# Self-attention with queries and values laid out by the host, weighing ahead of turning, and the first norm divided among three engines

**Trace summary.** The page is one execution under the profiler, slowest core; times in us unless marked ns, Lnnn a source line. Parts: engine busy times, 40 slices in busy tenths (PEclk is TensorE's granted clock), DMA queues, the critical chain, the costliest instruction groups (busy, mean ns, idle before and its releaser), DMA issues.

```text
span 526.2 us, 8125 instructions
## 1 busy us (share of the span) xinstructions
PE 369.7 (70%) x3089; PEld 270.0 (51%) x3089; DVE 309.2 (59%) x958; ACT 188.6 (36%) x312; POOL 187.3 (36%) x213
## 2 busy tenths in 40 slices
PE   1797798899756999986128949981356647897682
PEld 0465466576524666675014735761344636783552
DVE  6756878777765778775940000010688789765315
ACT  0343444433565555531014313420363423123322
POOL 5221313532433322020467565754353112620003
PEclk9887989799977999995557978997587655689687
DMA  8992000000000000001001011111400000000002
GB/s 267 421 383 70 1 1 2 1 3 1 1 1 0 2 1 2 2 26 56 0 25 56 30 50 41 46 40 61 134 2 1 0 1 1 0 2 0 1 0 81
DMA packets 17718, 23.88 MB, mean 45 GB/s; under 512 B 2320, under 2 KB 13712, under 8 KB 17040
## 3 DMA queue, kind: packets, MB, share of 16 engines
q1 hardware_dynamic: 15632, 19.16, 10.4%
q0 software_dynamic: 2048, 4.20, 2.6%
HBM read 17.06 MB, written 6.29 MB: 44 GB/s over the span
## 4 chain that ended last, share of the span: by engine, by line
PE 41%; DVE 23%; ACT 10%; another core or an unknown queue 8%; issue 6%; POOL 5%; DMA 2%; SPq 0%; DVEq 0%; POOLq 0%; ACTq 0%
PE bank L403 5%; PE bank L390 4%; PE bank L380 4%; ACT probs L438 3%; DVE probs L479 3%; PE bank L781 3%; PE bank L791 3%; PE bank L883 3%; ACT q_diag L1119 3%; PE bank L361 2%; PE bank L890 2%; DVE neg_max L450 2%; PE bank L759 2%; PE bank L539 2%
## 5 line engine op out<-in xcount | busy, mean ns | idle before, releaser
L351 POOL TENSOR_TENSOR scratch<-k_comp,con 128x512 f32<-128x512 f32 x32 | 33.5, 1049 | 96.6 <-PE bank L380 96.5
L450 DVE TENSOR_REDUCE neg_max<-bank 128x16 f32<-128x1024 f32 x34 | 41.6, 1224 | 42.0 <-PE bank L380 41.8
L390 PE MATMUL bank<-con,probs 128*128 128x128 f32 x272 | 40.7, 297 | 23.2 <-ACT probs L438 23.2
L523 POOL TENSOR_SCALAR var_e<-mv 128x4 f32<-128x4 f32 x32 | 8.5, 266 | 128.3 <-DVE mv L1504 56.0
L427 ACT COPY probsT<-bank 128x1024 f32<-128x1024 f32 x34 | 34.4, 1012 | 52.4 <-PE bank L390 52.4
L438 ACT ACTIVATE probs<-probs 128x1024 f32<-128x1024 f32 x34 | 35.9, 1056 | 43.6 <-DVE probs L479 43.6
L390 PEld LDWEIGHTS bank<-con,probs 128*128 128x128 f32 x272 | 32.0, 151 | 36.6 <-ACT probs L438 33.7
L539 PE MATMUL bank<-con,x_tok 128*128 128x128 f32 x80 | 20.8, 364 | 38.6 <-DVE x_tok L501 23.0
L1484 DVE TENSOR_TENSOR probsT<-bank,mb 128x512 f32<-128x512 f32 x7 | 4.8, 692 | 72.4 <-remote 45.7
L380 PE MATMUL bank<-scratch,q_diag 64*128 64x256 f32 x272 | 44.1, 448 | 0.0
L403 PE MATMUL bank<-v_pair,probsT 128*64 128x18 f32 x1088 | 41.6, 221 | 0.1
(11 more groups left out here) (270 smaller groups left out, 741.1 us busy)
## 6 DMA issues: line engine op xcount, KB each, us to landing
mw<-in_mw SPq DMA_DIRECT2D x2, 2048.0 KB, 14.4
choice_rows<-hT SPq DMA_DIRECT2D x1, 2048.0 KB, 14.3
con<-in_const SPq DMA_DIRECT2D x1, 1328.5 KB, 11.2
k_comp<-in_k_self SPq DMA_DIRECT2D x4, 256.0 KB, 5.9
hT<-in_v_self SPq DMA_DIRECT2D x4, 256.0 KB, 6.0
x_tok<-in_x SPq DMA_DIRECT2D x1, 1024.0 KB, 8.7
ctxT<-in_ctxT SPq DMA_DIRECT2D x1, 1024.0 KB, 8.2
token_rows<-x_tok SPq DMA_DIRECT2D x4, 256.0 KB, 2.3
```

The source lines that it names most:

```text
L351: mult(k_heads[:, i % 2], k_comp[:, i, :, None, :].to_broadcast([P, 2, HG, S]), hm, ALU.mult).then_inc(s["spread"], 1)
L390: last = nc.tensor.transpose(bank[:, 4 + hp // 4, (hp % 4) * P:(hp % 4 + 1) * P], probs[:, i % 2, hp * P:(hp + 1) * P], ident)
L450: have_m = link.mark(nc.vector.tensor_reduce(m, sc, AX, ALU.max, negate=True))
```

**Timings so far.**

| | before |
|---|---|
| time, median of 3 | 533.56 us (526.55 to 540.83) |
| profiled execution, time / span | 528.1 / 526.2 us |
| mean granted clock of TensorE | 0.821 |
| busy: PE / DVE / ACT / POOL | 369.7 / 309.2 / 188.6 / 187.3 us |
| chain of waits, by engine: PE / DVE / ACT / POOL | 41 / 23 / 10 / 5% |
| moved by DMA | 23.88 MB |

**Reference program.**

```python
# self-attention, 16 heads of 8, window of 32, no projections
qkv = src.reshape(B, S, H, d_head).transpose(0, 2, 1, 3)
attn = _sliding_attn(qkv, qkv, qkv, W)          # softmax(q k^T, masked) v
x = _layernorm(src + attn, ln1_g, ln1_b)
ff = jnp.maximum(x @ W1 + b1, 0.0) @ W2 + b2
return _layernorm(x + ff, ln2_g, ln2_b)
```

**Change tried.** The host now lays out the block-diagonal queries (2 MB) and the paired values with their columns of ones (2.25 MB); both are loaded straight to where they are used, in place of 1 MB of values. The copies and clearings that built them are gone. In every attention TensorE weighs tile i-2 before it turns tile i-1. In self-attention and cross-attention a few filler products keep TensorE running at the start. The norm's sums go to GpSimd, its statistics stay on VectorE, behind the shift, and its scaling goes to ScalarE; gain and bias are applied in the copy out of the turn.

```diff
-        def att_pe(pe, s, n, mask_lhs, mask_of, seed, have_q=None, have_v=None, beside=None, after_first=None):
+        def att_pe(pe, s, n, mask_lhs, mask_of, seed, have_q=None, have_v=None, beside=None, after_first=None, fill=(0, 0, 0)):
+            def keep_streaming(n):
+                for _ in range(n):
+                    nc.tensor.matmul(bank[:, 7, :], ident_bf[:, :], mask_bf[:, 0, None, :].to_broadcast([P, 8, S]),
+                                     start=True, stop=True)
...
+            keep_streaming(fill[0])
             for i in range(n + 2):
                 if i < n:
                     scores(i)
                 if after_first and i == 0:
                     after_first()
+                if i < 2:
+                    keep_streaming(fill[1 + i])
                 if beside and i == n:
                     beside(0)
-                if 1 <= i <= n:
-                    turn(i - 1)
                 if beside and i == n + 1:
                     beside(1)
                 if i >= 2:
                     weigh(i - 2)
+                if 1 <= i <= n:
+                    turn(i - 1)
...
@@ att_act
                 nc.scalar.activation(probs[:, i % 2], probs[:, i % 2], ACT.Exp).then_inc(s["exp"], 1)
+                if also:
+                    also(i)
@@ att_dve, step
-                if also:
-                    also(i if i is not None else j + 3)
                 if i is not None:
                     link.wait(have_m)
...
                                             r[:, :, None].to_broadcast([P, H, HD]), ALU.mult).then_inc(s["taken"], 1)
+                if also:
+                    also(i if i is not None else j + 3)
@@ sync
-                sp.dma_start(v_rows[:, 512 * q:512 * (q + 1)], io["v_self"][:, 512 * q:512 * (q + 1)]).then_inc(s_quad_in[q], 16)
-            sp.dma_start(x_tok[:, :, :], io["x"]).then_inc(s_x, 16)
+                sp.dma_start(q_diag[:, 4 * q:4 * q + 4], io["q_self"][:, 4 * q:4 * q + 4]).then_inc(s_q_in[q], 16)
+                sp.dma_start(v_pair[:, 8 * q:8 * q + 8], io["v_self"][:, 8 * q:8 * q + 8]).then_inc(s_quad_in[q], 16)
+                if q == 1:
+                    sp.dma_start(x_tok[:, :, :], io["x"]).then_inc(s_x, 16)
@@ gpsimd
-            nc.gpsimd.memset(v_pair[:, :, :, :], 0.0).then_inc(s_v_clear, 1)
...
             def norm1(i):
+                t = i - 4
+                if t == 0:
+                    pool.wait_ge(s_x, 16)
+                if 0 <= t < NT:
+                    pool.wait_ge(att["self"]["taken"], t + 1)
+                    tt(work[:, t], work[:, t], x_tok[:, t], ALU.add).then_inc(s_norm1["summed"], 1)
                 if i % 4 == 3 and 0 <= (i - 11) // 4 < NQ:
                     rstd_of(pool, ln["ln1"], (i - 11) // 4, link)
...
-                q = (i - 16) // 4
-                if i % 4 == 0 and 0 <= q < NQ:
+                q = (i - 18) // 4
+                if i % 4 == 2 and 0 <= q < NQ:
+                    own = with_b2[:, 4 * q:4 * q + 4]
                     pool.wait_ge(ln["ln1"]["y"], 4 * q + 4)
-                    tt(with_b2[:, 4 * q:4 * q + 4], x_side[:, 4 * q:4 * q + 4], rows[:, 4:5].to_broadcast([P, 4, D]),
-                       ALU.add).then_inc(s_side, 1)
+                    link(tt(own, x_side[:, 4 * q:4 * q + 4], rows[:, 0:1].to_broadcast([P, 4, D]), ALU.mult))
+                    tt(own, own, rows[:, 4:5].to_broadcast([P, 4, D]), ALU.add).then_inc(s_side, 1)
@@ tensor
-                   lambda i: pe.wait_ge(s_built, 2 * (i // 4) + 1), lambda i: pe.wait_ge(s_built, 2 * (i // 4) + 2),
-                   turn_first)
+                   lambda i: pe.wait_ge(s_q_in[i // 4], 16), lambda i: pe.wait_ge(s_quad_in[i // 4], 16),
+                   turn_first, fill=(8, 2, 8))
...
             att_pe(pe, att["cross"], NT, ident_bf[:, :], mb(1), True, cross_queries, beside=beside,
-                   after_first=lambda: queries(NQ - 1))
+                   after_first=lambda: queries(NQ - 1), fill=(0, 0, 6))
@@ scalar
-            att_act(act, att["self"], NT, False, lambda: ln_act(act, ln["ln1"], 0, 1))
-            act.wait_ge(s_w, 16 * N_W)
+            def norm1(t):
+                act.wait_ge(s_norm1["shift"], t // 4 + 1)
+                A(x_side[:, t], work[:, t], ACT.Identity, bias=var_e[:, t:t + 1], scale=rstd[:, t:t + 1])\
+                    .then_inc(ln["ln1"]["y"], 1)
+            def norm1_quad(q):
+                for t in range(4 * q, 4 * q + 4):
+                    norm1(t)
+            def turned1(q, other=None):
+                act.wait_ge(ln["ln1"]["yT"], q + 1)
+                A(xT[:, q * 512:(q + 1) * 512], bank[:, 7 if other is None else other, :], ACT.Identity, bias=col("ln1_b"),
+                  scale=col("ln1_g")).then_inc(ln["ln1"]["yT_out"], 1)
+            def first_turned():
+                act.wait_ge(s_w, 16 * N_W)
+                turned1(0, 1)
+            att_act(act, att["self"], NT, False, first_turned, also=lambda i: i >= 12 and norm1(i - 12))
+            norm1_quad(1)
...
+                if q + 2 < NQ:
+                    norm1_quad(q + 2)
                 if q + 1 < NQ:
-                    ln_act(act, ln["ln1"], q + 1)
+                    turned1(q + 1)
@@ vector
-            link(nc.vector.memset(q_diag[:, :, :, :], 0.0))
-            dve.wait_ge(s_v_clear, 3)
-            def build_quad(q):
-                dve.wait_ge(s_k_in[q], 16)
-                for rg, b in RG_B:
-                    last = cp(own_q(rg, b, 4 * q, 4), k_comp[rows_of(rg, b), 4 * q:4 * q + 4])
-                last.then_inc(s_built, 1)
-                dve.wait_ge(s_quad_in[q], 16)
-                for h in (0, 1):
-                    r = slice(64 * h, 64 * h + 64)
-                    last = cp(v_pair[r, 8 * q:8 * q + 8, :, h * (HD + 1):h * (HD + 1) + HD],
-                              v_rows[r, 512 * q:512 * (q + 1)].rearrange("p (b a e) -> p b a e", a=H // 2, e=HD))
-                last.then_inc(s_built, 1)
...
             def norm1(i):
-                if i % 4 == 1 and i // 4 + 1 < NQ:
-                    build_quad(i // 4 + 1)
-                if i == 4:
-                    dve.wait_ge(s_x, 16)
-                t = i - 4
-                if 0 <= t < NT:
-                    dve.wait_ge(att["self"]["taken"], t + 1)
-                    summed[t] = link.mark(tt(work[:, t], work[:, t], x_tok[:, t], ALU.add))
                 t = i - 5
                 if 0 <= t < NT:
-                    link.wait(summed[t])
+                    dve.wait_ge(s_norm1["summed"], t + 1)
                     told[t] = link.mark(nc.vector.bn_stats(stats[:, t], work[:, t]))
                 t = i - 6
                 if 0 <= t < NT:
                     link.wait(told[t])
                     nc.vector.bn_aggr(mv[:, t], stats[:, t]).then_inc(s1["stats"], 1)
-                t = i - 7
-                if i == 7:
+                q = (i - 12) // 4
+                if i % 4 == 0 and 0 <= q < NQ:
+                    r = slice(4 * q, 4 * q + 4)
+                    dve.wait_ge(s1["rstd"], q + 1)
+                    stt(var_e[:, r], mv[:, r, 0], -1.0, rstd[:, r], ALU.mult, ALU.mult).then_inc(s_norm1["shift"], 1)
...
-                if 0 <= t < NT:
-                    dve.wait_ge(s1["stats"], t + 1)
-                    centred[t] = link.mark(stt(x_side[:, t], work[:, t], mv[:, t, 0:1], rows[:, 0], ALU.subtract, ALU.mult))
-                t = i - 11
-                if 0 <= t < NT:
-                    link.wait(centred[t])
-                    dve.wait_ge(s1["rstd"], t // 4 + 1)
-                    stt(x_side[:, t], x_side[:, t], rstd[:, t:t + 1], rows[:, 1], ALU.mult, ALU.add).then_inc(s1["y"], 1)
-            build_quad(0)
```

More of the change, by code:

```diff
@@ L156, in build @@
         hT = sb("hT", [2, FC, 512])
-        v_rows = hT[:, 1].rearrange("p f n -> p (f n)")
         hT_flat = hT[:, :, :, :].rearrange("p a f n -> p (a f n)")
@@ L248, in build @@
         COL = {"bq": 0, "bk": 2, "b1": 4, "u": 8, "w": 9, "ln1": 10, "ln2": 11, "router": 12, "decay": 13,
-               "log_alpha": 14, "router_b": 15, "half_alpha": 16, "log_gamma": 17, "ed": 18, "eg": 19, "t": 20, "t2": 21, "t3": 22, "bq_scaled": 23}
+               "log_alpha": 14, "router_b": 15, "ln1_g": 16, "ln1_b": 17, "half_alpha": 18, "log_gamma": 19, "ed": 20, "eg": 21,
+               "t": 22, "t2": 23, "t3": 24, "bq_scaled": 25}
         def col(name, n=1):
@@ L261, in build @@
         s_quad_in = [sem(f"quad_in{q}") for q in range(NQ)]
-        s_built, s_v_clear = sem("s_built"), sem("s_v_clear")
+        s_q_in = [sem(f"queries_in{q}") for q in range(NQ)]
         s_w = sem("s_w")
@@ L311, in build @@
         s_mh, s_mhT, s_mo = (sem(n) for n in ("moe_h", "moe_hT", "moe_out"))
+        s_norm1 = names("norm1", "summed", "shift")
         s_side, s_shift = sem("s_side"), sem("s_shift")
@@ L420, in att_pe, with att_act @@
                     weigh(i - 2)
-        def att_act(act, s, n, pad, beside=None):
+                if 1 <= i <= n:
+                    turn(i - 1)
```

(76 more changed lines are left out.)

**Effect.** Run time went down by 5.8%.

The kernel takes 500.19 us (median of 10 runs, 497.61 to 506.45) against 533.96 us before; the ratio is 0.942, 95% interval 0.938 to 0.947. Four of the ten runs before, one of the ten after and the profiled run with the host's layout alone were slow, over 1.5% above the fastest of their kernel; all ratios take the other runs alone, whose means before and after are 530.7 and 500.0 us. The profiled execution took 497.79 us with a span of 496.0 us; the profiled span before is 30.2 us longer.

A forecast was written before the change was run, and what follows sets the result against it. TensorE was to bound self-attention: start 9 us, sixteen tiles 62, about 6 more, ending near 77 instead of 98, 21 us gained; cross-attention about 1 us. Forecast 511 us, 22 below the median of 533.56, range 501 to 521.

The forecast's parts named there:

- Self-attention bound by TensorE: Self-attention: VectorE's loop falls below TensorE's own work, so TensorE bounds the stage, ending near 77 us instead of 98: 21 us.
- The pace: Self-attention: each of sixteen tiles takes 3.85 us, as in a stretch of cross-attention, 62 us in all.
- The start: Start of self-attention: 11.4 us less 3.5 of clearing and 2.5 of copies, plus 8 fillers at about 0.46, gives 9 us.
- starting, draining and the later fillers: Self-attention: time besides the start and the sixteen tiles, taken as about 6 us.
- Cross-attention is already bound by TensorE: Cross-attention: TensorE sets its pace before the change, so it gains only about 1 us, at its start.
- Moving the norm off VectorE: Self-attention: sums to GpSimd, scaling to ScalarE, the rest behind the shift help shorten VectorE's two-tile loop; no size of its own.
- The feed-forward stage stays bound by TensorE: Feed-forward stage: no change in what bounds it, since the norms of later quads are ready in time.
- The slower case: Self-attention: TensorE without pauses held at its lower clock, 120 us for 16 tiles, about 568 us; chance of slower 0.02.

**Why the gain was larger than forecast.**

The forecast was 511 us, 22 below the median before. The kernel gained 33.8 us by the medians and 30.2 between the two profiled executions, and came 0.8 us below the low end of the range. The main cause of the gain is that TensorE no longer waits inside a tile of self-attention, above all not for VectorE to build queries and values. Self-attention took 98.2 us until the first feed-forward product and now takes 73.1, at 3.56 us a tile of TensorE's own work and a granted clock of 1.00 from 0 to 60 us; before, it took 5.4 us a tile. One such build in the chain of the kernel before (start us, us, what):

```profile
37.53 1.23 DVE neg_max L450
...
39.20 0.42 DVE q_diag L1266
...
40.52 0.42 DVE v_pair L1271
...
41.90 1.13 DVE probs L479
...
44.17 1.97 PE bank L390 x8
46.14 1.83 PE bank L403 x32
```

The copies stand between maximum and shift, and TensorE's products behind the pause take 1.97 and 1.83 us, where the same groups take 1.09 and 1.04 at the upper clock. With weighing put ahead of turning in the old kernel and nothing else, the first feed-forward product came at 92.9 us, 5.3 sooner. With the host's layout and the fillers added to that, the norm still whole on VectorE and its gains loaded early, it came at 75.9, another 17.0 sooner; the fillers are no part of it, as without them the changed kernel reached that point at 72.3 us. So most of the 25.1 us is the layout. What of it is waiting and what lower clock no run separates; an estimate from the traces: TensorE's products for mask, scores, turn and weighing were busy 73.9 us before and 64.2 after, so about 10 us are clock.

**Self-attention bound by TensorE: right, its size too small.** The forecast was 21 us; it was 25.1. The pace was taken as 3.85 us a tile from a stretch of cross-attention; it measured 3.56. The start was put at 9 us and came at 7.6. There the step that failed was counting the filler products at the start as coming behind VectorE's two casts and ahead of the first mask: the casts ended 2 us sooner, and the fillers ran while the queries were still landing. Against that, starting, draining and the later fillers took 8.5 us, where 6 were allowed.

**"Cross-attention is already bound by TensorE": wrong, and the largest miss.** The stage was credited with 1 us, at its start, and gave 5.6. The pace of 3.85 us a tile came from counting instructions in a stretch in which TensorE showed 96% busy. The chain of the kernel before, in that stage, shows a loop:

```profile
183.10 1.11 DVE probs L479
...
184.23 1.07 ACT probs L438
...
185.34 1.09 PE bank L390 x8
186.44 1.04 PE bank L403 x32
187.48 0.54 PE bank L361 x2
188.01 1.09 PE bank L380 x8
...
190.87 1.11 DVE probs L479
```

From shift to shift 7.77 us for two tiles, through ScalarE, TensorE and VectorE, and weighing lay in it although nothing in the loop needed it there. With weighing ahead of turning the chain of the same stage stays on TensorE:

```profile
180.91 0.43 PE bank L367 x2
181.35 1.06 PE bank L386 x8
182.41 1.04 PE bank L409 x32
183.45 1.02 PE bank L396 x8
184.48 0.43 PE bank L367 x2
```

With turning put back ahead of weighing, all else as changed, cross-attention took 66.56 us, as before; with the order alone changed in the old kernel it took 60.27. The order is the whole of that gain: the mean granted clock of the stage was 0.96 before and after, and without the fillers, which were to gain the 1 us, the stage took 60.28 us against 60.92 with them.

**Moving the norm off VectorE: right in effect, wrong in reason.** It was counted as work taken out of the loop. With the norm whole on VectorE again the kernel took 514.7 us, and VectorE waited 11.1 us at tile 7 for the last of the weights. With 3.4 MB more queued ahead of them they landed at 45.9 us in place of 37.7, and VectorE, no longer held up, came to the gains at 34.8 us, where in the kernel before it used them first at 52.7. With the gains loaded early the norm could stay whole, and the end of cross-attention came at 199.3 us against 199.4 in the changed kernel. What the division brought is that the weights' first use moved from tile 7 to tile 14. The forecast did not count that wait at all; that the change avoids it is luck.

**"The feed-forward stage stays bound by TensorE": wrong by 2.7 us,** counted from its first product to the second mask of cross-attention (62.7 us before, 65.4 after). The turning of the first quad now sits in TensorE's queue ahead of the last tiles and waits 2.1 us for ScalarE's scaling; behind it the granted clock falls to 0.50 from 70 to 75 us, the last turn takes 1.57 us in place of 1.02, and the first products take 6.30 us, where they took 5.58 before. That is 0.7 of the 2.7 us. With turning put back ahead of weighing, the clock stayed at 1.00 there although TensorE waited 1.7 us at the same place; the first products took 3.70 us and the stretch 63.0. Another 1.1 us is a wait of TensorE for VectorE. In the same trace GpSimd waits (us in total, times, longest) for ScalarE's scaling of a later quad before it gets to the second norm's roots, and VectorE for those:

```profile
POOL routing L645 <- ACT x_side L1107: 7.5, 2, 6.0
...
DVE work L1347 <- POOL rstd L535: 7.9, 1, 7.9
...
PE bank L774 <- DVE v_pair L1359: 1.1, 1, 1.1
```

Only the 1.1 us in the last row are TensorE's. That they come from GpSimd's wait is not shown: with turning put back GpSimd waited 1.8 us for the scaling in place of 7.5, and TensorE's 1.1 us stayed. The rest of the 2.7 us has no cause shown.

**The slower case,** TensorE held at its lower clock, which was forecast at about 568 us, did not come about: the granted clock was 1.00 from 0 to 60 us and fell only behind the 2.1 us wait at the end of self-attention.

**Open.** The code behind cross-attention took 296.6 us in the changed kernel, 298.7 before, and up to 306.9 in kernels that differ ahead of it or in the order of its last attention. So 2.1 us of the profiled difference have no cause shown here.

**What to carry to other kernels.**

An engine at 96% busy in a stretch is not proof that it bounds the stretch, as cross-attention's 5.6 us show: follow the chain for one round, and look for work in the loop that none of the others in it needs. When loads grow or an engine gets faster, look for the first reader of whatever is queued last, above all where one semaphore counts many transfers: with the norm whole on VectorE, loading its gains early under a semaphore of their own brought the end of cross-attention 10.8 us forward, about as much as the reordering alone in the old kernel (11.4 us). Read an experiment by marks at the stages' ends when unchanged code behind them varies by more than the effect.

**What the runs showed of the hardware.**

VectorE's two casts of 128x128 took 2.37 and 2.29 us in the kernel before, beside a clearing on GpSimd (timeline; start us, us, engine line operation):

```profile
1.18 3.94 POOL L609 MEMSET v_pair<- 128x4608 f32 x1
...
2.83 2.37 DVE L1256 CAST ident_bf<-con 128x128 bf16<-128x128 f32 x1 [2.83 <-DMA con<-in_const]
2.98 2.29 DVE L1258 CAST mask_bf<-con 128x128 bf16<-128x128 f32 x1
```

Without that clearing the first took a tenth:

```profile
2.92 0.23 DVE L1290 CAST ident_bf<-con 128x128 bf16<-128x128 f32 x1 [2.92 <-DMA con<-in_const]
```

The casts ended at 5.20 and 5.27 us, just behind the clearing's end at 5.12. The Trainium skill, "SBUF — State Buffer", section "SBUF: two separate sides", says that VectorE's two-port modes and GpSimd share a pair of ports, which one of them holds for a whole instruction while the other is blocked. The trace agrees, 2.37 us against 0.23, though no run changed the clearing alone.
